# Attention and feed-forward block: query halves in the other order, maxima one to two steps into their own unit, unit 0's operands in blocks, 98-row scores

## The chip, the cores and the metric

One core of a Trainium2 chip. TensorE (PE), VectorE (DVE), ScalarE (ACT) and GpSimd (POOL) each run an instruction stream of their own and wait for each other on semaphores; transfers are issued from SyncE's queue (SP, queue q1) and from ScalarE's queue (ACTq, queue q10), and both run on the same 16 DMA engines. The metric is the device time in microseconds.

## What is computed

Two batch elements of 1024 tokens and 128 channels go through a modulated layer norm, a latent attention of 16 heads, a second modulated norm, and a feed-forward block that takes the better half of the tokens.

```python
qkv = x @ c_attn_w.T + c_attn_b
q, k, v = (heads(t) for t in jnp.split(qkv, 3, axis=2))          # 16 heads of 8
q_lat, k_lat, v_lat = q @ q2l_w.T + q2l_b, k @ kv2l_w.T + kv2l_b, v @ kv2l_w.T + kv2l_b   # 32 wide
q_lat, k_lat = rope(q_lat), rope(k_lat)
q_for_k = q_lat @ wqk_w.T + wqk_b
att = softmax(where(causal, einsum('bhql,bhkl->bhqk', q_for_k, k_lat) * 32 ** -0.5, -inf))
y = einsum('bhqk,bhkl->bhql', att, v_lat) @ l2o_w.T + l2o_b      # then output projection, gate, residual
# second norm, router scores, top 512 of 1024 tokens, gelu MLP, weighted scatter, gate, residual
```

## The kernel before

A **unit** is four heads of one batch element: 8 units (`NU`), each with 1024 queries and 1024 keys, in two halves of 512. `HALVES = [1, 0]` (L44) is the order of the query halves in a unit: the second half first. `CHUNKS` (L46) lists a unit's 12 steps: one step is one block of 128 keys against one half of the queries. Half 1 has 8 steps (the last four on the diagonal, 512, 384, 256 and 128 queries wide), half 0 has 4, all on the diagonal. Below, `c` is the step in a unit, `t` the unit.

In a step TensorE makes the transposed scores of two pairs of heads (`scores`, L1114), ScalarE takes their exponential from PSUM (`exps`, L459), GpSimd zeroes what lies above the diagonal (L650), and two steps later (`LAG`) TensorE multiplies by the values (`values`, L1126). The exponential needs each query's maximum. It is found on an earlier pass: `max_scores` (L1086) makes scores with the queries on the partitions, 38 items per unit (`MAXES`, L59), each at most 512 columns in one PSUM bank; VectorE reduces each (`row_max`, L800). After the last item of a half `row_minima` (L808) negates the maxima, TensorE turns them (`turn`, L1106), ScalarE copies them and issues a transfer of 16 KB (`turned`, L476) that puts them as two extra contraction rows (a high and a low part) into `stack`, so that the scores come out shifted. `scores` waits for that row (`row_in`) at the first step of each half (L1228).

`stack` (two buffers, one per unit in turn) holds queries and keys as three row blocks of 32 (high, low, high of each), 96 rows, and the shift rows at 96 and 97; the scores contract over all 128 partitions, so rows 98 to 127 are zeroed once, in buffer 0 by GpSimd (L595) and in buffer 1 by a 1 MB copy (L374). Each unit brings 12 blocks of 256 KB into `stack`: for each half three of keys, issued on SP's queue (`load_half`, L344), and three of queries, issued on ScalarE's queue (`load_queries`, L467; for units 0 and 1 on SP's queue). They wait until the scores that read the buffer's old content are made: half 1's last step (c = 7) for its keys and queries, half 0's (c = 11) for the others. The operands come from a preparation two units ahead: `load_s8` brings q and k rows from a scratch in HBM, `project` (TensorE), `projected` (ScalarE), `rotate` (GpSimd), `map_q` (TensorE), `q_high` and `k_high` (ScalarE), `q_low` (VectorE), `k_low` (GpSimd).

The order in each engine is written out. `plan(t)` (L105) deals the 38 maxima of unit t + 1 over the steps c = 1 to 11 of unit t by estimated costs, and places the preparation of unit t + 2 (`JOBS`). `turn` comes at the end of a step once the half's items are made. Maxima, preparation and turns take PSUM banks 4, 5 and 7 in turn, and wait for the reader of the bank's last content.

Ahead of unit 0 stand: the first norm and the projections of all tokens (to 34 us), the preparation of unit 0 (`FIRST`, L245), and a pass t = -1 in which all 38 maxima of unit 0, the preparation of unit 1 and small maps (`gates`, `output_map`, `rows`) run with no scores (from 56 to 96 us). What follows the attention is done in four blocks of 512 tokens, in the order `ORDER = [0, 1, 3, 2]`: the first two while units 6 and 7 run (`LATE`, L69), the other two at the end (`TAIL`, L74).

```python
MAXES = [(ph, i, part, j, max(1, min(G, 512 // max_width(i, part))))
         for ph, q in enumerate(HALVES) for part in range(q, -1, -1) for i in range(4 * q, 4 * q + 4)
         for j in range(0, G, max(1, min(G, 512 // max_width(i, part))))]
```

## Time and profile before

| | us |
|---|---|
| median of 3 runs | 482.93 (482.38 to 485.0) |
| profiled execution | 482.28 |
| its span, first to last instruction | 480.4 |
| TensorE busy | 399.3 (83%) |
| VectorE busy | 309.5 (64%) |
| ScalarE busy | 267.1 (56%) |
| GpSimd busy | 196.9 (41%) |

Busy shares are means over stages with different limits. Matmuls are pipelined: the time that one occupies overlaps the next, so the chain of waits, which shows when each releases the next, tells a matmul's price better than its duration. The granted clock of TensorE has two levels, 2.4 GHz (1.00) and 1.2 GHz (0.50); a stretch may be a mixture.

### The profile page before, as it was taken

To read this page: it belongs to the slowest core of one execution; us is meant where nothing else is said; L and a number is where in the kernel's file an instruction comes from. 1 tells how busy PE (TensorE), PEld (TensorE's weight loads), DVE (VectorE), ACT (ScalarE), POOL (GpSimd) and SP (SyncE) were. 2 spreads that over 40 slices of the span, in tenths; PEclk is the share of its full clock that TensorE was granted. 3 is DMA by queue.
4 is the path that set the end of the run, shared out by engine and by line. 5 is a ranking of instruction groups with operands and counts; after the bars stand their busy time and mean duration, and the time that the engine had idled before them with its cause. 6 is when DMAs were issued, how large, how long until landed. Compare 5 with 4: busy or idle time off the path is not lost.

```text
span 480.4 us, 7044 instructions
## 1 busy us (share of the span) xinstructions
PE 399.3 (83%) x2354; PEld 232.9 (48%) x2354; DVE 309.5 (64%) x671; ACT 267.1 (56%) x398; POOL 196.9 (41%) x184
## 2 busy tenths in 40 slices
PE   0884289669998998998999999899979888997695
PEld 0641145344455555454645545555544544365455
DVE  4776288917766784784777578477747770801786
ACT  2254026146667766666675666676555478844370
POOL 8000064336546478566646646464501110025620
PEclk9995556959999999999899999999999989999598
DMA  8169992994299179439907934980792000000011
GB/s 285 63 165 313 159 150 44 150 126 56 71 130 124 18 139 128 57 93 133 108 26 135 127 46 101 128 105 1 113 127 26 3 1 1 2 0 1 0 46 46
DMA packets 22819, 42.64 MB, mean 89 GB/s; under 512 B 2272, under 2 KB 7040, under 8 KB 22624
## 3 DMA queue, kind: packets, MB, share of 16 engines
q1 hardware_dynamic: 16464, 31.08, 37.4%
q10 hardware_dynamic: 6320, 11.11, 16.4%
q8 instruction: 20, 0.33, 0.3%
q14 instruction: 15, 0.12, 0.1%
HBM read 9.68 MB, written 5.24 MB: 31 GB/s over the span
## 4 chain that ended last, share of the span: by engine, by line
PE 55%; DMA 20%; DVE 13%; issue 5%; ACT 4%; SPq 2%; ACTq 0%; DVEq 0%
DMA stack<-parts 15%; PE ps L1097 14%; PE ps L1136 10%; PE ps L1122 10%; DVE pm L804 5%; PE ps L1083 3%; PE ps L1195 3%; PE ps L1186 3%; DMA s<-q_scratch 2%; PE ps L1077 2%; PE ps L1101 2%; DMA xs<-in_x 2%; SPq L352 1%; PE ps L1006 1%; DMA s<-stack 1%
## 5 line engine op out<-in xcount | busy, mean ns | idle before, releaser
L804 DVE TENSOR_REDUCE pm<-ps 128x1 f32<-128x512 f32 (+3 forms) x304 | 192.1, 659 | 94.7 <-PE ps L1101 72.2
L464 ACT ACTIVATE probs<-ps 128x1024 f32<-128x1024 f32 (+1 forms) x192 | 152.1, 811 | 85.4 <-PE ps L1122 85.0
L1097 PE MATMUL ps<-stack 96*128 96x512 f32 (+3 forms) x384 | 140.1, 413 | 31.8 <-DMA stack<-parts 18.1
L1122 PE MATMUL ps<-stack 128*128 128x512 f32 (+3 forms) x384 | 116.8, 390 | 2.5 <-ACT probs L464 2.0
L1097 PEld LDWEIGHTS ps<-stack 96*128 96x128 f32 x384 | 72.5, 203 | 95.1 <-issue 77.5
L607 POOL TENSOR_TENSOR rope<-rope,tables 128x512 f32<-128x512 f32 x56 | 71.3, 1280 | 104.3 <-ACT rope L440 104.2
L650 POOL TENSOR_SCALAR_AFFINE_SELECT probs<-probs 128x512 f32<-128x512 f32 x64 | 40.8, 637 | 148.0 <-ACT probs L464 148.0
L1136 PE MATMUL ps<-probs,vu 128*32 128x512 f32 (+3 forms) x768 | 81.9, 499 | 5.1 <-ACT oc L496 5.0
L1122 PEld LDWEIGHTS ps<-stack 128*128 128x128 f32 x384 | 68.3, 198 | 18.1 <-issue 8.5
L440 ACT ACTIVATE rope<-ps,consts 128x512 f32<-128x512 f32 x64 | 43.4, 687 | 30.7 <-PE ps L1077 30.6
L1101 PE MATMUL ps<-maskb,identb 128*128 128x128 bf16 (+2 forms) x176 | 47.8, 271 | 0.0
L609 POOL TENSOR_TENSOR rope<-rope 128x512 f32<-128x512 f32 x28 | 35.7, 1276 | 2.2
L1077 PE MATMUL ps<-s,wsplit 96*128 96x512 f32 x64 | 32.8, 527 | 2.0 <-DMA s<-q_scratch 1.2
L1101 PEld LDWEIGHTS ps<-maskb,identb 128*128 128x128 bf16 x176 | 18.1, 103 | 24.9 <-issue 19.0
L1136 PEld LDWEIGHTS ps<-probs,vu 128*32 128x32 f32 x768 | 15.6, 108 | 23.1 <-issue 10.8
L1083 PE MATMUL ps<-rope,weights 128*128 128x512 f32 x32 | 21.0, 744 | 5.5 <-DVE rope L932 5.5
L796 DVE SCALAR_TENSOR_TENSOR parts<-ps,bqk,parts 128x512 fp32r<-128x512 f32 x16 | 12.0, 750 | 14.7 <-ACT parts L448 14.7
L616 POOL TENSOR_TENSOR parts<-rope,parts 128x512 fp32r<-128x512 f32 x14 | 17.9, 1277 | 3.1 <-ACT parts L456 3.1
L1077 PEld LDWEIGHTS ps<-s,wsplit 96*128 96x128 f32 x64 | 14.3, 225 | 9.7 <-issue 6.9
L448 ACT ACTIVATE parts<-ps,bqk 128x512 fp32r<-128x512 f32 x16 | 11.0, 687 | 12.3 <-PE ps L1083 11.8
L839 DVE RECIPROCAL recd<-ps 128x16 f32<-128x16 f32 x16 | 4.0, 251 | 20.7 <-PE ps L1145 20.7
L1195 PEld LDWEIGHTS ps<-w2g,parts 128*128 128x128 f32 x128 | 14.6, 192 | 1.7 <-issue 1.7
(134 smaller groups left out, 369.8 us busy)
## 6 DMA issues: line engine op xcount, KB each, us to landing
stack<-parts SPq DMA_DIRECT2D x60, 256.0 KB, 10.4
stack<-parts ACTq DMA_DIRECT2D x36, 256.0 KB, 9.3
s<-q_scratch SPq DMA_DIRECT2D x21, 256.0 KB, 4.5
q_scratch<-stack SPq DMA_DIRECT2D x2, 2048.0 KB, 9.8
xs<-in_x SPq DMA_DIRECT2D x4, 256.0 KB, 7.8
tables<-in_tables SPq DMA_DIRECT2D x1, 1024.0 KB, 10.2
stack<-stack SPq DMA_DIRECT2D x1, 1024.0 KB, 16.9
out_x<-late SPq DMA_DIRECT2D x4, 256.0 KB, 2.3
```

The costliest lines, as they stand in the source:

```text
L440: nc.scalar.activation(rope[:, rot, rope_at(u, a, half)], ps[:, prep_bank(u, "proj", n), :], ACT.Identity, bias=bias).then_inc(proj_ev, 1)
L464: nc.scalar.activation(probs[:, c % RING, 2 * pair:2 * pair + 2, 0:w], E[pair][:, :, 0:w], ACT.Exp).then_inc(exp_done, 1)
L607: nc.gpsimd.tensor_tensor(r, r, table[:, n:n + 512], ALU.mult).then_inc(rope_step, 1)
L609: nc.gpsimd.tensor_tensor(rope[:, 0, n:n + 512], rope[:, 0, n:n + 512], rope[:, 1, n:n + 512], ALU.add).then_inc(rope_done, 1)
L650: nc.gpsimd.affine_select(out=p, in_=p, compare_op=ALU.is_ge, fill=0.0, base=0, pattern=[[0, G], [1, 128]], channel_multiplier=-1).then_in ...
L804: nc.vector.tensor_reduce(pm[v % 2][:, i // 4, i % 4, j:j + heads, part], ps[:, work(t, "max", m), 0:heads * w].rearrange("p (j n) -> p j ...
L1077: mm(bank_free("proj", n, u, bank=prep_bank(u, "proj", n)), wsplit[:, 2 * a + rot, :], s8[:, a, 512 * half:512 * half + 512], start=True, ...
L1083: mm(bank_free("wqk", ph, u, bank=prep_bank(u, "wqk", ph)), wqk, rope[:, 0, rope_at(u, 0, half)], start=True, stop=True).then_inc(wqk_mm, 1)
L1097: ins = mm(bank[:, j, :], st[0:SR, 0, i // 4, j0 + j, 128 * (i % 4):128 * (i % 4) + 128], st[0:SR, 1, part, j0 + j, 0:w], start=True, stop ...
L1101: ins = mm(bank[:, :, w - 128:w], identb[:], maskb[:].rearrange("p (o n) -> p o n", o=1).to_broadcast([128, heads, 128]), start=False, sto ...
L1122: ins = mm(E[pair][:, n, 0:w], st[:, 1, k // 4, j, 128 * (k % 4):128 * (k % 4) + 128], st[:, 0, q, j, off:512], start=True, stop=True)
L1136: ins = mm(O[32 * j:32 * j + 32, off:512], vu[t % 2][:, k, j, :], probs[:, c % RING, j, 0:w], start=(k == 0), stop=(c in LAST), skip_group ...
```

## The change

Four edits. (1) `HALVES = [0, 1]`: the half with four steps runs first in every unit, `ORDER` becomes `[0, 1, 2, 3]`, and the late work of block 2 moves from `TAIL` into unit 7. (2) One plan over all steps: the maxima of unit v run from step 3 of unit v - 1 to step 1 of unit v, part 0 (keys 0 to 511) ahead of part 1; those of unit 0's half 1 in its own steps 0 to 2. The pass t = -1 is replaced by a list `PRE` with the eleven maxima of unit 0's half 0. The turn of half 1 then falls on step 2 of its own unit, and its row is used from step 4 on. (3) Unit 0's operands are read in blocks of 512 tokens (`load_first_s8`), the scratch is written in four parts, and the first rotations read PSUM directly. (4) Scores contract over 98 rows, and no zero rows are written. Both halves of the keys now wait for the last score of the unit that used the buffer. Queries of unit u, half 0, are issued at steps 9 and 10 of unit u - 2; half 1 at steps 1 and 2 of unit u - 1.

```diff
-HALVES = [1, 0]
+HALVES = [0, 1]
...
-         for ph, q in enumerate(HALVES) for part in range(q, -1, -1) for i in range(4 * q, 4 * q + 4)
+         for ph, q in enumerate(HALVES) for part in range(q + 1) for i in range(4 * q, 4 * q + 4)
...
+LATE = {...
+        (NU - 1, 6): [("f2", 0)], (NU - 1, 7): [("f2", 1)], (NU - 1, 8): [("yT", 2)], (NU - 1, 9): [("x1", 2)],
+        (NU - 1, 10): [("z", 2), ("weights", 0)], (NU - 1, 11): [("zT", 2), ("router", 2)]}
+TAIL = [("norm", 1), ("rank", 0), ("yT", 3), ("x1", 3), ("f1", 2), ("z", 3), ("fin", 0), ("fin", 1), ("zT", 3),
+        ("router", 3), ("gelu", 2), ("f2", 2), ("compare", 1), ("f1", 3), ("gelu", 3), ("weights", 1), ("f2", 3),
+        ("rank", 1), ("fin", 2), ("fin", 3)]
...
+SHIFT = {2: 3}
+PREP = [(2, 0, "proj", 0), (2, 1, "proj", 1), (3, 0, "proj", 2), (3, 1, "proj", 3), (5, 0, "wqk", 0), (5, 1, "proj", 4),
+        (6, 0, "proj", 5), (6, 1, "wqk", 1), (7, 0, "proj", 6), (7, 1, "proj", 7)]
...
+QUERIES_AT = {}
+for _u in range(1, NU):
+    _at = {0: [(1, 0), (1, 1), (2, 0)], 1: [(4, 1), (5, 0), (5, 1)]} if _u == 1 else \
+        {0: [(9, 1), (10, 0), (10, 1)], 1: [(13, 1), (14, 0), (14, 1)]}
+    for _ph in range(2):
+        for _s, (_c, _p) in enumerate(_at[_ph]):
+            QUERIES_AT[(0 if _u == 1 else NC * (_u - 2)) + _c, _p] = (_u, _ph, _s)
+
+MAX_AT = {0: (0, 2), 1: (5, 13), **{v: (NC * (v - 1) + 3, NC * v + 1) for v in range(2, NU)}}
...
+                if m + 1 in NM_END:
+                    turns.setdefault(g + 1, []).append(("turn", NM_END.index(m + 1), v))
...
+        for left, rest in ((4, [("scores", 0, t)]), (3, [JOBS.get((g, 0))] + [("scores", 1, t)]),
+                           (2, turns.get(g, []) + [("values", 0, t)]), (1, [JOBS.get((g, 1))] + norm)):
...
+PRE = [("max", m, 0) for m in range(NM_END[0])] + [("turn", 0, 0)] + [("proj", n, 1) for n in EARLY_PROJ[:4]]
...
+            def load_first_s8(half):
+                n = slice(512 * half, 512 * half + 512)
+                sp.wait_ge(qkH_done, 2 * half + 2)
+                sp.wait_ge(qkL_done, 2 * half + 2)
+                for s, part in enumerate((0, 1, 0)):
+                    sp.dma_start(s8[s * 32:(s + 1) * 32, :, n].bitcast(F32),
+                                 q8[0:32, part::2, n].bitcast(F32)).then_inc(first_s8[half], 16)
...
+            def load_keys(u, half):
+                n = slice(512 * half, 512 * half + 512)
+                sp.wait_ge(kH_done, 2 * u + half + 1)
+                sp.wait_ge(kL_done, 2 * u + half + 1)
                 if u >= 2:
-                    sp.wait_ge(score_mm, 2 * (NC * (u - 2) + LAST[ph] + 1))
+                    sp.wait_ge(score_mm, 2 * NC * (u - 1))
                 for s, part in enumerate((2, 2, 3)):
                     sp.dma_start(stack[u % 2][s * 32:(s + 1) * 32, 1, half].bitcast(F32),
                                  parts[:, part, n].bitcast(F32)).then_inc(keys_in[half], 16)
...
+            load_first_s8(0)
+            store_q8(0)
+            load_first_s8(1)
+            for i in range(1, QD):
+                store_q8(i)
+            load_keys(0, 0)
...
+            for u in range(2, NU):
+                if u + 1 < NU:
+                    load_s8(u + 1)
                 for half in HALVES:
+                    load_keys(u, half)
...
+                            if (g, n) in QUERIES_AT:
+                                load_queries(*QUERIES_AT[g, n])
...
-                    ins = mm(E[pair][:, n, 0:w], st[:, 1, k // 4, j, 128 * (k % 4):128 * (k % 4) + 128],
-                             st[:, 0, q, j, off:512], start=True, stop=True)
+                    ins = mm(E[pair][:, n, 0:w], st[0:SR + 2, 1, k // 4, j, 128 * (k % 4):128 * (k % 4) + 128],
+                             st[0:SR + 2, 0, q, j, off:512], start=True, stop=True)
...
                 for rot, table in ((0, cosT), (1, sinT)):
-                    dve.wait_ge(proj_ev, proj_count(0, PROJ.index((a, half, rot))))
-                    r = rope[:, rot, rope_at(0, a, half)]
-                    ins = nc.vector.tensor_tensor(r, r, table[:, n:n + 512], ALU.mult)
-                then(ins)
+                    i = PROJ.index((a, half, rot))
+                    dve.wait_ge(proj_mm, proj_count(0, i))
+                    ins = nc.vector.scalar_tensor_tensor(out=rope[:, rot, rope_at(0, a, half)],
+                                                         in0=ps[:, BANK["proj", i, 0], :],
+                                                         scalar=cols[:, QB + 2 * a + rot:QB + 2 * a + rot + 1],
+                                                         in1=table[:, n:n + 512], op0=ALU.add, op1=ALU.mult)
...
                 for c in range(NC):
+                    if c in (0, LAST[0] + 1):
                         pe.wait_ge(row_in[HALVES[CHUNKS[c][0]]], 16 * (t + 1))
```

With this plan a middle unit t reads, in the order of TensorE (s: a pair's scores, m: a maximum of unit t, m': of unit t + 1, p and wqk: preparation of unit t + 2, v: values):

```
step 0  m m s m s m v          step 1  m s m s v            step 2  s p s turn(half 1) v p
step 3  m' s m' p s m' v p norm        step 4  wait for the row of half 1, then m' s m' s m' v m'
```

On ScalarE's queue the blocks of half 1's queries of unit t + 1 go out behind the exponentials of step 1 (second pair) and step 2 (both pairs); the row of half 1 behind them, at step 2.

## Rows read from the trace of the kernel before

**Rows 1.** Busy time by stage: start:end, length, engines, granted clock, DMA share, GB/s

```profile
34.05:56.20 22.15, 6.99 (x12) 3.02 (x12) 11.16 (x19) 7.25 (x12) 0.00 (x0) 0.56 1.05 260
56.20:96.20 40.00, 31.58 (x99) 19.27 (x99) 31.92 (x64) 13.77 (x29) 17.73 (x14) 0.67 0.76 122
96.20:142.20 46.00, 39.98 (x216) 23.22 (x217) 27.80 (x49) 27.90 (x39) 22.31 (x22) 0.87 0.68 95
...
183.30:223.90 40.60, 38.22 (x237) 21.32 (x238) 28.29 (x52) 27.10 (x40) 26.09 (x25) 1.00 0.69 98
...
348.50:394.70 46.20, 39.55 (x249) 22.77 (x249) 32.14 (x78) 26.77 (x36) 5.06 (x9) 0.96 0.33 40
...
440.50:480.40 39.90, 28.00 (x256) 20.23 (x256) 28.29 (x85) 14.10 (x21) 14.66 (x12) 0.83 0.09 28
```

**Rows 2.** Timeline of TensorE where unit 2 begins: start, us, instruction, idle before

```profile
183.28 0.70 PE L1122 MATMUL ps<-stack 128*128 128x512 f32 x2
...
186.95 0.66 PE L1097 MATMUL ps<-stack 96*128 96x128 f32 x4 [1.06 <-DMA stack<-parts]
```

**Rows 3.** Chain of waits in unit 2: start, us until the next, what

```profile
193.20 0.91 PE ps L1083 x2
...
194.88 1.00 PE ps L1136 x8
...
196.38 0.29 PE ps L1077
196.66 0.23 PE ps L1097
196.90 0.48 PE ps L1122 x2
```

**Rows 4.** Timeline around the start of the maxima and of the loop

```profile
40.94 0.68 DVE L937 TENSOR_TENSOR parts<-rope,parts 128x512 fp32r<-128x512 f32 x1
...
56.26 1.09 PE L1097 MATMUL ps<-stack 96*128 96x128 f32 x4 [9.67 <-DMA stack<-parts]
...
96.19 1.19 PE L1122 MATMUL ps<-stack 128*128 128x512 f32 x2 [0.39 <-ACT nmT L482]
```

**Rows 5.** Groups by line, VectorE, 183.3 to 223.9 us: busy us, mean ns

```profile
L804 DVE TENSOR_REDUCE pm<-ps 128x1 f32<-128x512 f32 (+3 forms) x38 | 24.1, 659 | 10.5 <-PE ps L1101 7.8 <-PE ps L1097 2.1
```

**Rows 6.** Transfers issued in 130.4 to 159.2 us: count, KB each, median us to landing

```profile
stack<-parts ACTq DMA_DIRECT2D x6, 256.0 KB, 9.0
stack<-parts SPq DMA_DIRECT2D x6, 256.0 KB, 9.3
```

**Rows 7.** Busy time in the stretch in which these blocks move (columns as in the first group)

```profile
134.00:159.00 25.00, 23.09 (x152) 12.76 (x151) 15.78 (x30) 17.89 (x26) 13.12 (x13) 1.00 0.96 118
```

**Rows 8.** Timelines of the two queues: issue of shift rows, and of key blocks

```profile
96.12 0.63 ACTq L488 DMA_DIRECT2D stack<-nmT  x1
...
173.52 0.67 ACTq L488 DMA_DIRECT2D stack<-nmT  x1
...
174.25 10.43 SPq L352 DMA_DIRECT2D stack<-parts  x6
...
183.82 0.66 ACTq L488 DMA_DIRECT2D stack<-nmT  x1
```

**Rows 9.** Transfers moving in 174.5:175.5, 183.8:190.9 and 191:194.4; a row's packets have 512 B

```profile
DMA packets 38, 0.02 MB, mean 25 GB/s; under 512 B 2, under 2 KB 34, under 8 KB 38
...
DMA packets 481, 0.89 MB, mean 126 GB/s; under 512 B 48, under 2 KB 48, under 8 KB 480
...
DMA packets 263, 0.43 MB, mean 127 GB/s; under 512 B 29, under 2 KB 61, under 8 KB 263
```

**Rows 10.** Transfers moving in 97:106.2, then q10 in 106.2:111.4: packets, MB, share

```profile
DMA packets 634, 1.16 MB, mean 126 GB/s; under 512 B 66, under 2 KB 66, under 8 KB 634
...
q1 hardware_dynamic: 634, 1.16, 106.2%
...
q10 hardware_dynamic: 32, 0.02, 4.1%
```

**Rows 11.** Busy time behind a wait of TensorE (columns as in the first group)

```profile
99.10:103.40 4.30, 0.00 (x0) 0.01 (x1) 0.00 (x0) 2.06 (x3) 3.35 (x3) 0.50 1.06 126
103.40:108.80 5.40, 5.38 (x19) 4.29 (x19) 2.05 (x3) 2.05 (x3) 0.87 (x2) 0.52 1.06 124
```

**Rows 12.** Timeline of the tail: the copy that begins the last compare

```profile
462.52 0.17 DVE L851 COPY scol<-ps 128x8 f32<-128x8 f32 x1 [2.06 <-PE ps L1179]
```

More of the change, by code:

```diff
@@ L96 @@
-KH_STEP = {5: 1, 7: 0}
-KL_STEP = {6: 1, 8: 0}
-STEP_COST, COPY_COST, HIGH_COST, JOB_COST, LATE_COST, BEFORE_COST, MAX_COST = 400, 600, 600, 650, 800, 2000, 90
-def plan(t):
-    prep, first = t + 2 < NU, FIRST_MAX if t >= 0 else 0
-    act = [(G * w + STEP_COST + COPY_COST * (c in COPY_STEP) if t >= 0 else BEFORE_COST) +
-           HIGH_COST * (c in KH_STEP and prep) +
-           JOB_COST * sum(JOBS.get((c, p), ("norm", 0))[0] != "norm" and prep for p in range(2)) +
-           LATE_COST * len(LATE.get((t, c), ())) for c, (_, _, _, _, w) in enumerate(CHUNKS)]
-    cost = [max_width(i, part) * n + MAX_COST for _, i, part, _, n in MAXES]
-    steps, m, at, phases = [], 0, 0, 0
-    for c in range(NC):
-        mine = []
-        while m < NM and c >= first and at + cost[m] / 2 < sum(cost) * sum(act[first:c + 1]) / sum(act[first:]):
-            at += cost[m]
-            mine.append(("max", m))
-            m += 1
-        order = []
-        for left, rest in ((4, [("scores", 0)]), (3, [JOBS.get((c, 0)), ("scores", 1)]),
-                           (2, [("values", 0)]), (1, [JOBS.get((c, 1))])):
+EARLY_PROJ = [0, 1, 4, 5, 2, 3, 6, 7]
@@ L1032, in _, with bank_free @@
             last = {}
[L1034 to L1036 removed]
+            def bank_free(kind, n, u, bank=None):
+                bank = BANK[kind, n, u] if bank is None else bank
                 content_read(bank)
@@ new lines, in _ @@
+            output_map()
+            pe.wait_ge(memsets, 9)
+            for kind, n, u in PRE:
+                if kind == "max":
+                    max_scores(u, n)
+                elif kind == "turn":
+                    for r in range(3):
+                        rows(r)
+                    turn(u, n)
+                else:
+                    project(u, n)
+            pe.wait_ge(bc_done, 3)
+            pe.wait_ge(wo_done, 1)
+            for t in range(NU):
+                if t < 2:
+                    pe.wait_ge(key_ones, t + 1)
+                for c in range(NC):
+                    if c in (0, LAST[0] + 1):
```

430 lines of the change are left out of this document (210 added, 220 removed).

## The prediction

> **What bounds the kernel now.** I read the busy time by stage first [rows 1], then the timeline of TensorE at a unit's start [rows 2], the chain of waits [rows 3], and last the views of the transfers [rows 6 to 10]. In a middle unit TensorE is busy for 38.2 of 40.6 us at full clock, VectorE for 28.3 and ScalarE for 27.1: TensorE is the bound, and 2.4 us per unit is all that better order could give back. The one wait in it that is not another engine's is 1.06 us for key blocks [rows 2]. The other losses lie at the ends: in 34 to 56.2 us TensorE works 7.0 of 22.2 us, waiting for unit 0's operands, and in 56.2 to 96.2 us it runs unit 0's maxima with no scores beside them, at a mean clock of 0.67. From here on T0 is the start of a unit's step 0.
>
> The transfers are nearly as full as TensorE. A unit brings twelve blocks of 256 KB into `stack` (6 of keys, 6 of queries), and they move at 118 GB/s over 134 to 159 us, with the DMA engines at 0.96 [rows 6, 7]; over 97 to 106.2 us with nothing else it is 1.16 MB in 9.2 us, 126 GB/s [rows 10]. One block takes 256 KB / 126 GB/s = 2.1 us, twelve take 25 us of a unit's 41.
>
> **Start of the loop.** Scores now wait for half 0 of unit 0 alone. Before, the first half's operands were complete at 41.6 us and its first maxima began at 56.26 us, after 9.67 us of waiting for the blocks [rows 4]. By blocks of x the reads start earlier and the scratch stores, which stood ahead of them, end earlier; rotating straight out of PSUM drops a ScalarE hop but keeps VectorE's three steps. I take 1.5 us for all of it (bounds 0 and 3): maxima at 54.7 us, that is 41.5, 0.9 us to the first packet, six blocks x 2.1. Eleven reductions x 0.66 [rows 5] plus 1.6 us to the first end at about 63.5, minima and three broadcast matmuls at half clock (5 us, by the wqk matmuls' 0.9 at full clock [rows 3] doubled) bring the turn to 69, copy and the row transfer add 3.5: scores start at 72.5 us instead of 96.19 [rows 4], 24 us earlier.
>
> **Unit 0.** Of its 38 maxima 27 now sit in its steps 0 to 2. VectorE needs 27 x 0.66 = 18 us for them [rows 5], with a scores' share of PE beside, part of it at half clock (the clock granted in 99.1 to 108.8 us was 0.5, after waits, until TensorE had run on [rows 11]); minima, turn and row follow, so step 4 starts some 26 us after the start, at 98.5. Steps 4 to 11 hold 28.5 us of TensorE work (27 as below, and four projections and a wqk more), plus 4 us for late blocks and the clock. Unit 0 ends at 131 us, against 142.2 [rows 1]: **-11 us**. So half of the early start is given back at once; bounds -16 and -6.
>
> **Units 1 to 6, where it is decided.** Three edits meet. With half 1 last, both halves of the keys are read until the unit's last score, so both halves of the next keys (six blocks, SP) can only be issued at T0 - 1; before, three of them went 9 us ahead of T0 (174.25 against 183.28 [rows 2, 8]). The queries of half 0 (three blocks, ScalarE's queue) go at steps 9 and 10, about T0 - 5 to T0 - 3, those of half 1 (three blocks, the same queue) at steps 1 and 2. And because the maxima reach to step 1 of their own unit, the shift row of half 1 is turned at step 2, and issued on ScalarE's queue as the next thing after those three blocks, at about T0 + 9.7; TensorE waits for it at the head of step 4. Behind that wait stand all scores, values and maxima of steps 4 to 11, and behind them the exponentials and reductions.
>
> When does the row land? Before it had slack of most of a unit. Two rows show what 16 KB do: issued at 173.52 [rows 8] all its 32 packets of 512 B moved within 174.5 to 175.5 [rows 9], the queues being empty; issued at 183.82 with one block ahead of it in its queue and others beside, none moved before 190.9, all by 194.4 [rows 9]. In the new order twelve blocks stand before it. They begin to move at T0 - 3.3 and need 25 us: the row lands at **T0 + 21.5**. Lower bound T0 + 14 (ScalarE's queue always first: its three last blocks from T0 + 7 on), upper T0 + 23.
>
> When does TensorE want it? Steps 0 to 3 hold, by pieces of the chain [rows 3] (a pair of 512-wide scores 0.48, values of a 512-wide chunk 1.0 and narrower ones by width, a 512-wide maximum 0.23, masked ones 0.36, a projection 0.29): 3.1 + 2.0 + 2.5 + 3.8 = 11.4 us. At step 3 the first maximum of the next unit asks for key blocks that land at T0 + 9 to T0 + 11 instead of T0 + 7.6: 2 us, inside the same wait. From the row on, 38.2 - 11.4, some 27 us of TensorE work remain, 0.7 of waits for reductions, and the half clock after an idle of 8 us: in 103.4 to 108.8 us, after 4.3 us idle, 5.4 us passed at 0.52 [rows 11], which costs half of it, 2.7; I take 0.8 (0 to 2.7), since the drop may come in some units only. A unit: 21.5 + 27 + 0.7 + 0.8 = 50 us. Before, units 1 to 5 took (348.5 - 142.2) / 5 = 41.3 and unit 6, which already loses time among the late steps, 46.2 [rows 1]. Five x 8.7 and 7.5 in unit 6 (no preparation in it, its late waits stay): **+51 us**.
>
> Here a rule speaks against the wait. In the trace the row issued at 96.12 [rows 8], alone in its queue, had no packet moving while the other queue moved 634; its 32 came after 106.2 [rows 10]. The Trainium skill ("DMA: Bandwidth & Descriptors", Queues, rings and completion order) says that each DMA engine takes turns between the queues it has work for, a packet from each. By that rule a row pays little for the other queue's blocks, and only its own queue's three count; the time would be near that of rival B. These 10 us in the trace disagree with it.
>
> **Unit 7 and the tail.** No blocks are loading, so the row of half 1 is in time. Nine maxima (3.3 us) and block 2's yT, x1, zT and router (3.2) move into the unit; of the sum, 1.5 falls into waits: **+5 us** (0 to 7). The tail loses block 2's chain, but the last compare (10 us of VectorE from 462.5 on [rows 12]) sets its end, and on TensorE `compare 1` now stands behind f2 of block 2, which waits for its gelus: norm, rank, yT, x1, z, zT, router, gelu and f2 come to 22 us after the last values, as the 22 before. **-0.5** (-5 to +1).
>
> **The rest at nothing.** 98 contraction rows in place of 128 leave columns and so TensorE's time as it is (96-row and 128-row matmuls stand beside each other at 0.23 and 0.24 [rows 3]); the 1 MB copy of zero rows goes, hidden in both. The GpSimd moves (rotations a step later, memset of two rows) have the slack of the wait; without that cover up to 1 us a unit.
>
> **The sum** is made on the profiled execution: span 480.4, run 482.28, 1.9 around it; the median is 482.93, 0.65 above. 480.4 - 11 + 51 + 5 - 0.5 = 524.9; + 1.9 + 0.65, so I forecast **528 us**.
>
> **The rivals.** A, above: the row of half 1 comes after all twelve blocks. Chance 0.68; 508 to 546 by its bounds (units 47.5 to 52, and those of unit 0).
> B: ScalarE's queue is served first, the row lands at T0 + 15 to T0 + 17: units of 44.5, 6 x 3.2 = 19, so 480.4 - 11 + 19 + 4.5 + 2.5 = 495. Chance 0.13. For it: blocks of the two queues alternated, 9.0 and 9.3 us to landing [rows 6]; against it, [rows 10].
> C, the other side: the row goes out before the blocks, in 3 us, as at 173.52. Step 4 then waits for T0 + 12.7, and step 6 for the half 1 queries: units of 41.7, +2 for the six; 480.4 - 11 + 2 + 4.5 + 2.5 = 478 us, 1% faster (469 with the best of unit 0 and the tail). It holds as long as the row lands before T0 + 13.5. Chance 0.16.
> D: the start doesn't come early, because unit 0's own row waits behind half 1's blocks too: up to 6 us on A, 0.03.
>
> **How the numbers follow.** The likeliest is A, 528. The range must leave out no more than 2 in 10: it takes A with its bounds and most of B, 492 to 546; C is left out. A measurement of this kernel can tell about 0.5% from no change: faster by more 0.13 (most of C), within 0.06 (C's slow end and B's fast one), slower 0.81 (the rest).
>
> **What would show it.** In the profile after: first scores at 70 to 75 us; unit 0 ends at 126 to 136; units 1 to 6 some 50 us apart, each with one idle of TensorE of 5 to 9 us ahead of step 4's first scores or maxima, released by the row's transfer, with the DMA engines at 0.95 or more until then; VectorE and ScalarE idle with it; clock 0.5 behind it. Unit 7 has none. If TensorE's idle there is below 2 us, or row packets move before T0 + 13, A is wrong; if the wait is there and units are under 46, B is right. If unit 0 ends after 140, the start was mis-sized.

## The result: 596.0 us against 482.9, slower by more than forecast

| | before | after |
|---|---|---|
| median, same chip | 482.86 us | 596.03 us (594.9 to 600.7) |
| ratio | | 1.232 (95%: 1.226 to 1.238) |
| profiled span | 480.4 us | 593.1 us |
| mean granted clock of TensorE | 0.919 | 0.806 |
| first scores to unit 1's first scores | 96.2 to 142.2 us | 71.6 to 140.0 us |
| units 1 to 6, each | 40.6 to 46.2 us | 57.8 to 59.1 us |
| unit 7 and tail | 85.7 us | 103.4 us |

The forecast was 528 us, with a range up to 546: the direction and the wait were right, the size was not. First the page of the kernel after, its rows for TensorE, the clock and the transfers, in 40 slices of 14.8 us:

```profile
PE   1855898998389858984898589878975988898864
...
PEclk9995666599598967997799579967985799979678
DMA  8299464706902970296039503940293000000011
```

From the tenth slice on one pattern returns in each middle unit: the transfers full, then TensorE low, then the clock low while TensorE is busy and no transfer runs. Busy time by stage, with the columns of [rows 1]: the start, unit 0, a middle unit, unit 6, unit 7, the tail.

```profile
56.20:71.50 15.30, 13.05 (x30) 6.51 (x30) 7.31 (x17) 4.96 (x9) 2.24 (x2) 0.61 0.65 102
71.50:139.50 68.00, 63.06 (x250) 35.58 (x248) 39.97 (x69) 32.13 (x47) 31.56 (x30) 0.69 0.47 72
...
197.30:255.90 58.60, 47.14 (x243) 24.74 (x236) 29.66 (x51) 27.72 (x41) 25.94 (x25) 0.83 0.49 69
...
430.00:489.00 59.00, 46.28 (x246) 25.75 (x242) 31.26 (x74) 26.92 (x36) 6.54 (x11) 0.77 0.36 44
489.00:545.00 56.00, 47.74 (x291) 28.27 (x288) 21.84 (x63) 32.88 (x46) 4.92 (x8) 0.94 0.00 1
545.00:593.10 48.10, 32.17 (x259) 22.50 (x257) 24.23 (x71) 13.68 (x20) 15.75 (x13) 0.73 0.08 23
```

VectorE, ScalarE and GpSimd do in a unit what they did before (29.7, 27.7 and 25.9 us against 28.3, 27.1 and 26.1 [rows 1]). TensorE is busy 9 us longer with the same work, at clock 0.83, and idle 11.5 us instead of 2.4. The view of waits over the whole kernel names the idle: total, times, longest.

```profile
PE ps L1117 <- DMA stack<-nmT: 32.3, 5, 8.0
PE ps L1117 <- DMA stack<-parts: 19.9, 7, 8.9
```

Unit 3 in detail, from its first score to the next unit's, in busy time:

```profile
255.90:269.80 13.90, 12.14 (x86) 6.80 (x80) 7.32 (x14) 8.50 (x15) 8.59 (x10) 1.00 1.06 126
269.80:277.70 7.90, 0.00 (x0) 0.00 (x0) 0.50 (x2) 0.20 (x1) 6.72 (x6) 0.75 0.83 105
277.70:287.40 9.70, 9.66 (x30) 5.27 (x31) 3.61 (x6) 3.29 (x4) 0.00 (x0) 0.50 0.00 0
287.40:294.20 6.80, 5.23 (x26) 2.67 (x24) 6.03 (x11) 4.40 (x7) 1.28 (x1) 1.00 0.00 0
294.20:297.60 3.40, 3.40 (x11) 1.04 (x11) 1.18 (x2) 0.97 (x2) 2.53 (x2) 0.50 0.04 12
297.60:314.00 16.40, 15.36 (x93) 8.26 (x91) 10.98 (x19) 10.44 (x15) 6.95 (x8) 1.00 0.41 87
```

and its timeline of TensorE, where the idle before an instruction stands in brackets:

```profile
269.11 0.60 PE L1165 MATMUL ps<-consts,oc 128*128 128x128 f32 x4
277.74 0.69 PE L1117 MATMUL ps<-stack 96*128 96x384 f32 x1 [8.02 <-DMA stack<-nmT]
...
292.33 0.47 PE L1117 MATMUL ps<-stack 96*128 96x512 f32 x1 [1.15 <-DVE pm L820]
...
299.91 0.47 PE L1117 MATMUL ps<-stack 96*128 96x512 f32 x1 [0.71 <-DVE parts L812]
```

The issues on the two queues beside it (the blocks of half 1's queries, then the row):

```profile
255.56 4.21 SPq L367 DMA_DIRECT2D stack<-parts  x6
...
260.95 0.55 ACTq L489 DMA_DIRECT2D stack<-parts  x1
261.75 0.56 ACTq L489 DMA_DIRECT2D stack<-parts  x1
262.75 0.55 ACTq L489 DMA_DIRECT2D stack<-parts  x1
...
264.37 0.66 ACTq L504 DMA_DIRECT2D stack<-nmT  x1
```

T0 is 255.9: the row goes out at T0 + 8.5, TensorE stops at T0 + 13.9, the row releases it at T0 + 21.8, and 36.3 us more pass until the next T0. Of these, 9.7 us directly behind the wait and 3.4 us behind a short idle of 1.15 us run at half clock with TensorE busy throughout.

### The profile page after: what moved, and what is told of

It is laid out like the page before. It is cut to its first block and busy times, and to the rows that moved or that the text cites. A ratio compares the mean times of both kernels' runs of the same rounds, so it can differ in the third digit from the quotient of the medians.

```text
span 593.1 us, 7109 instructions
## 1 busy us (share of the span) xinstructions
PE 463.6 (78%) x2354; PEld 261.1 (44%) x2354; DVE 311.4 (52%) x671; ACT 268.0 (45%) x392; POOL 192.3 (32%) x184
## 5 line engine op out<-in xcount | busy, mean ns | idle before, releaser
L1117 PE MATMUL ps<-stack 96*128 96x512 f32 (+3 forms) x384 | 155.7, 459 | 68.9 <-DMA stack<-nmT 32.3
L1117 PEld LDWEIGHTS ps<-stack 96*128 96x128 f32 x384 | 82.6, 232 | 145.4 <-issue 86.1
L1142 PE MATMUL ps<-stack 98*128 98x512 f32 (+3 forms) x384 | 128.7, 428 | 3.7 <-ACT probs L477 2.0
L1156 PE MATMUL ps<-probs,vu 128*32 128x512 f32 (+3 forms) x768 | 97.1, 584 | 3.8 <-ACT oc L512 3.8
L1142 PEld LDWEIGHTS ps<-stack 98*128 98x128 f32 x384 | 75.8, 224 | 22.0 <-ACT probs L477 7.7
L454 ACT ACTIVATE rope<-ps,consts 128x512 f32<-128x512 f32 x56 | 38.2, 688 | 49.6 <-PE ps L1097 47.9
L1121 PE MATMUL ps<-maskb,identb 128*128 128x128 bf16 (+2 forms) x176 | 54.1, 307 | 0.0
L1103 PE MATMUL ps<-rope,weights 128*128 128x512 f32 x32 | 25.5, 891 | 6.3 <-DVE rope L956 6.2
L1156 PEld LDWEIGHTS ps<-probs,vu 128*32 128x32 f32 x768 | 16.6, 116 | 23.6 <-issue 14.0
L1215 PE MATMUL ps<-w2g,parts 128*128 128x128 f32 x128 | 19.9, 328 | 6.0 <-issue 5.3
L1215 PEld LDWEIGHTS ps<-w2g,parts 128*128 128x128 f32 x128 | 19.2, 241 | 9.5 <-issue 8.5
L1097 PEld LDWEIGHTS ps<-s,wsplit 96*128 96x128 f32 x64 | 13.9, 220 | 21.2 <-issue 20.7
```

Of the source, the lines that this page charges most:

```text
L454: nc.scalar.activation(rope[:, rot, rope_at(u, a, half)], ps[:, BANK["proj", n, u], :], ACT.Identity, bias=bias).then_inc(proj_ev, 1)
L1097: mm(bank_free("proj", n, u), wsplit[:, 2 * a + rot, :], s8[:, a, 512 * half:512 * half + 512], start=True, stop=True).then_inc(proj_mm, 1)
L1117: ins = mm(bank[:, j, :], st[0:SR, 0, i // 4, j0 + j, 128 * (i % 4):128 * (i % 4) + 128], st[0:SR, 1, part, j0 + j, 0:w], start=True, stop ...
L1121: ins = mm(bank[:, :, w - 128:w], identb[:], maskb[:].rearrange("p (o n) -> p o n", o=1).to_broadcast([128, heads, 128]), start=False, sto ...
L1142: ins = mm(E[pair][:, n, 0:w], st[0:SR + 2, 1, k // 4, j, 128 * (k % 4):128 * (k % 4) + 128], st[0:SR + 2, 0, q, j, off:512], start=True, ...
L1156: ins = mm(O[32 * j:32 * j + 32, off:512], vu[t % 2][:, k, j, :], probs[:, c % RING, j, 0:w], start=(k == 0), stop=(c in LAST), skip_group ...
```

## The experiments

Two theories of the half clock were set against each other first. **I**: it is the price of the idle ahead of step 4. **K**: it comes of the 98 rows. Beside them stands the queue: is the row late because of the blocks? Unless more are named, a time is that of one run; the median of the kernel before on the same chips is 483 to 486 us. Unit 0 took 61.6 to 72.2 us in the runs whose edit leaves TensorE's work in it as it is, so a difference of a few us between two whole times says little, and the readings go by the stretch that an edit touches.

### 1. 128 rows again, in the kernel after

```diff
-                    ins = mm(E[pair][:, n, 0:w], st[0:SR + 2, 1, k // 4, j, 128 * (k % 4):128 * (k % 4) + 128],
-                             st[0:SR + 2, 0, q, j, off:512], start=True, stop=True)
+                    ins = mm(E[pair][:, n, 0:w], st[:, 1, k // 4, j, 128 * (k % 4):128 * (k % 4) + 128],
+                             st[:, 0, q, j, off:512], start=True, stop=True)
...
```

Further lines zero rows 98 to 127 first.

> The kernel after, with one part undone: scores contract over all 128 rows again (rows 98 to 127 of buffer 0 are zeroed by GpSimd at the start, those of buffer 1 by a copy of 0.96 MB in unit 0). Theory I, idle: TensorE's half clock in the kernel after (some 235 us of its span against 78 before) comes from the idle of 8 us ahead of step 4 of each unit; then the rows change nothing: 590 to 600 us, half clock still over 200 us. Theory K, rows: the clock is lost because the scores work on 98 rows and not on 128 (in unit 0 it fell at 79.2 us with no idle of TensorE before it); then half clock is left only behind the waits for the row, some 5 us in each of six units and little in unit 0: units of 50 us, unit 0 ends near 131, in all 520 to 545 us.

587.4 us; half clock still 194 us of the span (231 in the kernel after), both a little below what theory I allowed. Unit 3's stretch behind the row:

```profile
279.30:289.30 10.00, 9.99 (x30) 5.57 (x31) 3.62 (x6) 3.62 (x4) 0.00 (x0) 0.50 0.00 0
```

Ten us at half clock, as with 98 rows. K does not hold in the middle units. (The fall at 79.2 us in unit 0, from which K took its start, was not quite without idle: short idles of TensorE, 0.43 and several times 0.13 us, stand at 76.9 to 79.3 us.)

### 2. 98 rows, in the kernel before

```diff
-                    ins = mm(E[pair][:, n, 0:w], st[:, 1, k // 4, j, 128 * (k % 4):128 * (k % 4) + 128],
-                             st[:, 0, q, j, off:512], start=True, stop=True)
+                    ins = mm(E[pair][:, n, 0:w], st[0:SR + 2, 1, k // 4, j, 128 * (k % 4):128 * (k % 4) + 128],
+                             st[0:SR + 2, 0, q, j, off:512], start=True, stop=True)
```

> The kernel before, with one edit: scores contract over 98 rows (the zero rows are still written, nobody reads them). No wait moves. Theory I: within 1 us of the kernel before, 482 to 484 us. Theory K: TensorE's clock falls in the middle units, where it is nearly always busy; between 15 and 100 us more, with half-clock stretches in units 1 to 5, where the kernel before has 3.4 us in all.

485.2 us, beside 485.9 of the kernel before. Unit 2, to be compared with the row of [rows 1] for the same stretch:

```profile
183.00:223.50 40.50, 38.18 (x238) 21.29 (x236) 28.17 (x52) 27.07 (x40) 25.99 (x25) 1.00 0.69 99
```

The same busy time, the same clock. Fewer rows cost nothing where nothing else makes the clock fall; what is left of K is at most the 9 us of the first run, and the clock varies by more than that from one run to the next (unit 0 has 41 us at half clock in the kernel after, and 15 in run 7). It is not shown.

### 3. The row ahead of half 1's blocks

```diff
-        {0: [(9, 1), (10, 0), (10, 1)], 1: [(13, 1), (14, 0), (14, 1)]}
+        {0: [(9, 1), (10, 0), (10, 1)], 1: [(15, 0), (15, 1), (16, 0)]}
...
+                if u >= 2 and half:
+                    sp.wait_ge(queries_in[1], 48 * (u + 1))
```

> The kernel after, with the order of the transfers changed: half 1's queries of the next unit are issued in steps 3 and 4, behind the row, and half 1's keys behind those queries. Six blocks then stand ahead of the row and not twelve; they move from T0 - 3.3 to T0 + 9.3, and the row, issued at about T0 + 8.5, should land by T0 + 11. If the row waited behind the queue of blocks, TensorE's idle ahead of step 4 goes from 8 us to under 1.5. Theory I: with the idle the half clock goes too, units of 42 to 44, in all 490 to 510 us. Theory K: the idle goes but half clock stays in all units, 530 to 560 us. If the row's lateness had another cause than the blocks, the idle stays and the time with it, 590 us.

537.7 us, 58 less. In unit 3 (T0 at 240.0) the issue of the row, then the only wait of TensorE for a transfer:

```profile
248.10 0.66 ACTq L506 DMA_DIRECT2D stack<-nmT  x1
```

```profile
249.43 0.66 PE L1119 MATMUL ps<-stack 96*128 96x128 f32 x4 [0.89 <-DMA stack<-parts]
```

The row landed at 250.4, 2.3 us after its issue, and nothing waits for it; units 2 to 5 take 44.9 to 47.9 us. Ten to fourteen us in each of units 2 to 6 hang on the place of six blocks in the queues. The theories' times both missed: 28 us above I, and inside K's range for a reason that K doesn't have.

### 4. Both edits

> The two edits together: 128 rows, and the row ahead of half 1's blocks. Theory K and the queue: no wait for the row and no half clock in the middle units, which take 41 to 43 us each; unit 0 ends near 131 instead of 142, and the whole takes 468 to 485 us, about the kernel before or 2% faster. Theory I: as row first alone, 490 to 510.

528.1 us (four runs, 518.2 to 533.6, with mean clocks of 0.908 to 0.866). The sum of the two edits at the length that theory K gave, 468 to 485, did not come. It has one middle unit without any half clock, unit 5:

```profile
339.00:382.00 43.00, 38.94 (x235) 21.10 (x234) 28.80 (x51) 27.27 (x40) 22.17 (x22) 1.00 0.52 74
```

So the new order itself, with no wait for the row and at full clock, takes 43 us where the old one takes 40.6 [rows 1]. It is idle for 4.1 us instead of 2.4; the longest idles are 1.2 us for a reduction, 0.9 for keys, 0.7 for an operand half and 0.5 for a copy. The steps show what the half clock adds in the kernel after (us from one step's first exponential to the next step's):

| step | 0 | 1 | 2 | 3 | 4 | 5 | 6 | 7 | 8 | 9 | 10 | 11 | sum of 4 to 11 |
|---|---|---|---|---|---|---|---|---|---|---|---|---|---|
| after, unit 3 | 2.9 | 1.5 | 5.1 | 12.8 | 5.3 | 6.2 | 8.3 | 5.7 | 2.7 | 3.0 | 2.5 | 2.0 | 35.7 |
| both edits, unit 5 | 2.9 | 1.5 | 4.7 | 3.7 | 2.9 | 5.0 | 6.7 | 5.7 | 2.7 | 3.0 | 2.5 | 2.0 | 30.5 |

9.5 us of wait in steps 2 and 3, 5.2 us more in steps 4 to 6, where the half clock lies. The runs whose middle units hold the same work agree on how a unit adds up: TensorE's busy time, less half of the part of it at half clock, is 38.3 to 39.5 us in every one of units 1 to 5 of the kernel after and of runs 1, 3, 4, 7, 8, 9 and 12. What differs between them is the idle and the half clock.

### 5. TensorE kept busy while it waits

The wait stays, the idle goes.

```diff
+                    if c == LAST[0] + 1 and 1 <= t <= NU - 2:
+                        pe.wait_ge(exp_done, 2 * NC * t + 2 * (c - 1) + 1)
+                        for _ in range(8):
+                            mm(E[0][:, 0, :], wqk, tables[:, 0:512], start=True, stop=True)
                     if c in (0, LAST[0] + 1):
                         pe.wait_ge(row_in[HALVES[CHUNKS[c][0]]], 16 * (t + 1))
```

> The kernel after; in units 1 to 6 TensorE makes eight matmuls that nobody needs (128 rows, 512 columns, single precision, into the bank that the next scores overwrite) between step 3 and the wait for half 1's row. A single such matmul takes 0.9 us at full clock [the maps of q in rows 3], so they fill some 7 of the 8 us of the wait; the row comes no earlier. Theory I: the half clock behind the wait (9.8 us in unit 3, 277.7 to 287.5) is the price of the idle; with TensorE busy in it the granted clock stays 1.0 or is back at once, each unit takes 4 to 5 us less, 560 to 572 us in all. Rival W: the clock stays low because of what TensorE runs behind the wait (maxima on 96 rows, narrow values), and not because of the idle; then the half clock behind the wait stays and the time is 588 us or more.

578.1 us, 18 less although work was added. Units 2 to 6 fell from 291.8 us together to 274.8, their half clock from 109 us to 41. Unit 1 became 8.5 us longer: its wait is of another kind (at step 3, for keys), so the filler came on top. Some 8 us of the gain were won before unit 1's first exponential, where the edit adds nothing: they are scatter. In unit 3 (unit starts at 254.2) the filler, the first maximum behind it, and then the busy time behind the row:

```profile
270.54 7.03 PE L1257 MATMUL ps<-tables,weights 128*128 128x512 f32 x16
277.01 0.74 PE L1117 MATMUL ps<-stack 96*128 96x384 f32 x1
```

```profile
278.40:287.50 9.10, 7.84 (x44) 4.10 (x43) 7.14 (x14) 6.42 (x8) 1.28 (x1) 1.00 0.01 2
```

At 1.00 from the row on: the work up to the next wait for a reduction took 9.5 us (277.0 to 286.5) instead of 13.4 (277.7 to 291.2). The half clock behind the wait is the price of the idle, 3.9 us here. Theory I holds for this stretch; its 560 to 572 was missed because of unit 1 and because half clock behind the short idles stayed.

### 6. Maxima that end in the unit before

```diff
-MAX_AT = {0: (0, 2), 1: (5, 13), **{v: (NC * (v - 1) + 3, NC * v + 1) for v in range(2, NU)}}
+MAX_AT = {0: (0, 2), 1: (5, 10), **{v: (NC * (v - 1) + 3, NC * v - 2) for v in range(2, NU)}}
```

> The kernel after, with one part undone: the maxima of unit v end in step 10 of unit v - 1 (unit 1's too), so half 1's row is turned in step 11 of the unit before, and is issued on ScalarE's queue ahead of half 1's queries and about when the keys are issued. If the row was late because twelve blocks stand ahead of it, it now has at most three to five and lands before T0 + 10; the idle ahead of step 4 goes, as with the row first: 530 to 545 us. Its maxima are packed into eight steps in place of eleven, which may cost up to 2 us a unit in waits for VectorE. If the wait at step 4 stays, the blocks are not the cause: 585 us or more.

558.7 us. The wait for the row is gone in the middle units (in the one that starts at 310.9 it was issued at 308.6, ahead of half 1's six blocks, and landed at 317.5, with the last of the blocks issued before it), but they take 48.4 to 51.7 us, some 4 us more than with the row first; unit 0 took 76 us. Unit 3:

```profile
261.00:310.40 49.40, 43.14 (x238) 22.56 (x238) 28.75 (x51) 27.44 (x40) 25.23 (x24) 0.94 0.56 84
```

So undoing either half of the pairing cures the wait: the maxima that reach into their own unit, or the blocks ahead of the row. Of the 4 us, some 2 are idle (6.3 us in this row, 4.1 in the units with the row first), which is what was allowed for the packing; the rest is half clock and busy time, and its cause stays open.

### 7. The row on a queue of its own

```diff
+                if ph == 1:
+                    return
                 act.dma_start(stack[v % 2][SR:SR + 2, 0, half].bitcast(F32).rearrange("p j n -> p (j n)"),
                               nmT[half]).then_inc(row_in[half], 16)
...
+            def row_out(v):
+                pool.wait_ge(nmT_done, 2 * v + 2)
...
+                pool.dma_start(stack[v % 2][SR:SR + 2, 0, 1].bitcast(F32).rearrange("p j n -> p (j n)"),
+                               nmT[1]).then_inc(row_in[1], 16)
...
```

> The kernel after; half 1's row is issued from GpSimd's queue, where no other transfer stands, and not behind the three blocks on ScalarE's queue; twelve blocks are still issued before it on the two other queues. If only the blocks of its own queue hold a transfer up (each engine takes turns between the queues, as in rival B), the row lands within 4 us of its issue, by T0 + 13, the idle ahead of step 4 falls below 2 us, and the time is that of the row first, 530 to 545 us. If the row comes after everything that was issued before it on any queue, as [rows 10] and the forecast have it, it lands at T0 + 20 or later, the idle stays at 7 us or more, and the time at 585 to 600 us.

590.6 us. Unit 3, the issue on GpSimd's queue and the wait of TensorE that it ends:

```profile
266.40 0.64 POOL L648 DMA_DIRECT2D stack<-nmT  x1
```

```profile
279.19 0.69 PE L1129 MATMUL ps<-stack 96*128 96x384 f32 x1 [7.87 <-DMA stack<-nmT]
```

Alone on a third queue, the row still landed at 279.1, 12.7 us after its issue and within 0.5 us of the last of the twelve blocks issued before it on the other two; none of its packets moved before 276.1. The third queue by itself is not slow: in unit 7, where no blocks move, the same issue landed after 2.5 us. In these runs a transfer comes after what was issued before it, on whichever queue. The rule of the Trainium skill ("DMA: Bandwidth & Descriptors", Queues, rings and completion order), that an engine takes turns between the queues it has work for, would have had it land at about T0 + 13; this run disagrees, as [rows 10] did. Why turns were not taken here is open. What cures is fewer bytes issued ahead (3, 6), and not another queue.

### 8. Block 2's late work back in the tail

```diff
-        (NU - 1, 6): [("f2", 0)], (NU - 1, 7): [("f2", 1)], (NU - 1, 8): [("yT", 2)], (NU - 1, 9): [("x1", 2)],
-        (NU - 1, 10): [("z", 2), ("weights", 0)], (NU - 1, 11): [("zT", 2), ("router", 2)]}
...
+        (NU - 1, 6): [("f2", 0)], (NU - 1, 7): [("f2", 1)], (NU - 1, 11): [("weights", 0)]}
...
```

`TAIL` becomes that of the kernel before.

> The kernel after, with one part undone: yT, x1, norm, zT and router of block 2 go back from unit 7 into the tail, with the tail in the order of the kernel before. The forecast had the move at +3.2 us in unit 7 and a few us less in the tail. If that is its size, unit 7 is 2 to 4 us shorter than in the kernel after and the tail 2 to 5 us longer: 592 to 600 us in all. If the late work is what makes unit 7 ten us longer (54 us from its first to its last exponential against 42 before), unit 7 falls to 46 us or less and the whole to 585 us.

581.0 us. Unit 7 is 4.0 us shorter from its first to the end of its last exponential (50.8 against 54.8; 43.2 in the kernel before), as allowed; the tail from there on is not longer but 5.6 us shorter. These 9.6 us are the edit's; most of the other 5 were won before unit 1, where it changes nothing. The tail of the kernel after, then of this one:

```profile
545.30:593.10 47.80, 31.87 (x257) 22.42 (x256) 24.23 (x71) 13.43 (x19) 15.75 (x13) 0.73 0.08 23
```

```profile
537.00:579.30 42.30, 30.64 (x276) 21.28 (x268) 28.27 (x85) 14.18 (x22) 15.81 (x13) 0.79 0.08 26
```

VectorE's timeline says why: in the kernel after, the copy that begins the last compare stands behind block 2's f2,

```profile
575.21 0.69 DVE L926 TENSOR_TENSOR late<-ps,bc 128x512 f32<-128x512 f32 x1 [9.77 <-PE ps L1215]
575.82 0.16 DVE L867 COPY scol<-ps 128x8 f32<-128x8 f32 x1
```

and waits 9.8 us for it; with block 2 in the tail it begins 24.7 us after the last exponential instead of 30.6 (23.2 in the kernel before, [rows 12]):

```profile
561.69 0.17 DVE L867 COPY scol<-ps 128x8 f32<-128x8 f32 x1 [3.69 <-PE ps L1199]
```

### 9. All maxima of unit 0 first

```diff
-MAX_AT = {0: (0, 2), 1: (5, 13), **{v: (NC * (v - 1) + 3, NC * v + 1) for v in range(2, NU)}}
+MAX_AT = {1: (5, 13), **{v: (NC * (v - 1) + 3, NC * v + 1) for v in range(2, NU)}}
...
+    [("max", m, 0) for m in range(NM_END[0], NM)] + [("turn", 1, 0)] + [("proj", n, 1) for n in EARLY_PROJ[:4]]
...
```

> The kernel after, with one part undone: all 38 maxima of unit 0 run before its first scores. The forecast says that half of the early start is given back in unit 0 by the 27 maxima that stand in its steps 0 to 2. So scores start about 20 us later, at 90 to 96 us; unit 0 is 15 to 22 us shorter than the 68 us of the kernel after, and unit 1 starts within 5 us of where it does there, 136 to 146 us. If the maxima in its first steps are free beside the scores, unit 0 keeps its 60 us or more and unit 1 starts at 152 us or later. Middle units as in the kernel after, 57 to 59 us: 590 to 600 us in all, or 605 to 620.

605.6 us. The first exponential comes 17.6 us later, unit 0 takes 57.6 us (first exponential to first exponential) instead of 68.1, and unit 1 starts 7 us later: 60% of the early start is given back in unit 0. That lies between the two cases: unit 0 is 10.5 us shorter and not 15 to 22, and the whole time is at the near edge of the other case. Unit 0's row suggests a reason:

```profile
90.00:147.00 57.00, 51.97 (x208) 27.85 (x208) 23.63 (x40) 30.99 (x46) 31.42 (x30) 0.67 0.60 87
```

It has fewer matmuls than the kernel after's unit 0, and yet a clock of 0.67.

### 10 and 11. Half 1 first again

The order of the halves undone with what hangs on it (late work, keys freed by each half's last score, maxima in steps 1 to 11 of the unit before); the start and the 98 rows kept. The second of the two also has the preparation in the steps of the kernel before.

```diff
-HALVES = [0, 1]
+HALVES = [1, 0]
...
-MAX_AT = {0: (0, 2), 1: (5, 13), **{v: (NC * (v - 1) + 3, NC * v + 1) for v in range(2, NU)}}
+MAX_AT = {0: (0, 3), 1: (4, 11), 2: (NC + 3, 2 * NC - 1), **{v: (NC * (v - 1) + 1, NC * v - 1) for v in range(3, NU)}}
```

> The kernel after with the order of the halves undone and what hangs on it (half 1 first, ORDER and the late work as before, keys of each half freed by that half's last score, maxima of unit v in steps 1 to 11 of unit v - 1 again); kept are the start in blocks, the list ahead of unit 0 (now half 1's 27 maxima, with half 0's eleven in unit 0's first steps), and 98 rows. My theory: the row that is needed within the unit, half 0's at step 8, has 28 us; no wait in units 1 to 6, which take 41 to 42 us as before, no half clock in them; scores start at 82 to 88 us against 96, unit 0 takes 50 to 55 us against 46: 474 to 482 us in all. Rival: 98 rows and the new plan's packing alone cost clock in the middle units: 495 to 530 us.

572.1 us (four runs), ratio 1.184 (1.176 to 1.192), far from the 474 to 482 expected. No unit waits for a row any more, but the key blocks now come late. Around step 1 of unit 3:

```profile
264.50:275.00 10.50, 2.33 (x17) 1.26 (x15) 1.07 (x4) 2.07 (x3) 4.16 (x4) 0.78 1.05 126
275.00:287.50 12.50, 12.50 (x47) 7.32 (x47) 5.10 (x9) 5.26 (x6) 1.27 (x1) 0.50 0.50 88
```

A wait of 8.2 us for blocks, and 13 us of half clock behind it: the same picture with another releaser.

```diff
-PREP = [(2, 0, "proj", 0), (2, 1, "proj", 1), (3, 0, "proj", 2), ...
+PREP = [(0, 0, "proj", 0), (0, 1, "proj", 1), (1, 0, "proj", 2), ...
```

> The kernel with half 1 first again, as the earlier run of that name, but with the preparation of unit t + 2 in the steps of the kernel before, so that the key blocks are issued some 4 to 8 us earlier (there TensorE waited 8.2 us in each middle unit for key blocks at step 1, and half clock lay behind it). Theory: an idle of several us, whatever it waits for, costs its length and half a dozen us of clock; without it the middle units take 41 to 43 us at clock 1.0, and the whole 480 to 510 us, unit 0 and 1 taking 115 to 130 us together since unit 1's blocks come late there too. Rival: 98 rows and the early start leave the middle units at 48 us or more also without a wait for blocks.

543.6 us (four runs), ratio 1.125 (1.119 to 1.131), a miss by 34 us at the near end. Unit 0, unit 2 and unit 4:

```profile
88.00:167.00 79.00, 59.63 (x246) 33.25 (x245) 37.23 (x65) 33.19 (x47) 37.12 (x34) 0.72 0.49 73
...
216.50:260.00 43.50, 39.99 (x237) 22.64 (x238) 30.22 (x54) 27.47 (x40) 26.36 (x25) 0.96 0.57 87
...
305.00:354.50 49.50, 44.44 (x239) 25.05 (x239) 28.66 (x51) 27.57 (x40) 22.72 (x22) 0.86 0.52 82
```

Unit 2 comes near the old length; units 3 to 5 still wait 3.5 to 4.1 us for keys at step 1 (unit 6 is idle there for 4.3 us), and 3.4 to 13.7 us of half clock lie around each wait. What still makes these keys late was not found. Unit 0 takes 79 us; by the plan, unit 1's preparation and blocks have only unit 0 to happen in with the early start, where the kernel before had the pass ahead of it, but this was not tested. The order of the halves is thus one way to make transfers late, not the only one in this change; the rival of run 11 is not settled, since no middle unit was without a wait for keys.

### 12. Row first, and block 2 in the tail

> Two single edits on the kernel after, put together: the row ahead of half 1's blocks (537.7 us alone) and block 2's late work back in the tail (581.0 us alone, against 596.0). If the two places where they act are separate, the gains add: 537.7 - 15.0 = 523 us, 518 to 530, units 2 to 5 at 43 to 48 us, and the tail some 42 us from the last exponentials against 48.7 in the kernel after. Still 8% above the kernel before: unit 0 at 65 to 72 us, unit 1 at 52 to 55 and the middle units' 2 to 5 us each are left. If the tail's gain was the clock's scatter and no order, 532 us or more.

520.5 us (four runs), ratio 1.078 (1.071 to 1.086): the two gains add (58.3 and 15.0 of 596.0 give 522.7), so closely in part by chance, since run 3 had lost 6 us in unit 7 (61.3 us, 24 of them at half clock, against 54.8 in the kernel after). No run came under the kernel before. The profiled run, 514.4 us, is 32 us longer than it: 17 lie in units 2 to 6 (44.1 to 49.5 us each), 12 in unit 1 (53.4), 7 in unit 7 and the tail, and at unit 1's first exponential it is 4 us ahead, since unit 0 (68.7) gives back most of the early start.

## Why the prediction was right and wrong

**Right: the mechanism and its place.** Rival A happened as told. The row of half 1 was reckoned for T0 + 21.5 and in unit 3 released TensorE at T0 + 21.8; twelve blocks at 126 GB/s set that time, the row first took the wait away, and a queue of its own did not. Units 2 to 6 waited 3.9 to 8.0 us for it. Unit 1 reached the same length by the wait for key blocks at step 3, 8.9 us, which the forecast had put at 2 and inside the other. C fell because the row does go out behind the blocks, B because queues don't matter (7). Steps 0 to 3 were nearly right: 13.9 us, of which 1.07 wait for keys and 0.6 for the minima, where 11.4 of work and 2 of wait were put down. Scores started at 71.6 us, 72.5 forecast, in part by luck: the turn came at 65.8 and not at 69, and 5.8 us passed behind it where 3.5 were put.

**Wrong: the half clock behind the wait, "0.8 (0 to 2.7)".** This is the step that failed. The bound of 2.7 came from one stretch, 5.4 us at 0.52 behind 4.3 us of idle [rows 11], and the value was cut below it, "since the drop may come in some units only". It came in every unit with the wait, and the stretch behind the row lasted 9.0 to 9.7 us in units 2 to 5 and 16.6 in unit 6. Short idles, for which no half clock was put at all, added stretches of 3.4 us and more. Unit 3 from the row on took 36.3 us and not 28.5. By its rows above, TensorE is busy for 33.7 us of them, 13.1 at half clock: at full clock that is the 27 us of the forecast. So the half clock costs 6.5 us where 0.8 was put (run 5 won 3.9 of them back), and 2.6 us are idle where 0.7 was put. Units 1 to 6, in the kernel after and before:

```profile
139.50:489.00 349.50, 279.37 (x1426) 149.36 (x1426) 180.07 (x331) 165.96 (x238) 130.58 (x128) 0.81 0.46 64
142.20:394.70 252.50, 232.88 (x1432) 131.01 (x1430) 174.36 (x333) 162.46 (x236) 125.60 (x123) 0.99 0.61 84
```

They are 97 us longer, 51 forecast: 50.5 us more of idle, and 46.5 us more of busy time for the same work at a lower clock. The forecast had 46 and 4.8. The wait was sized well; the clock was short by 42 of the 68 us missed.

The trace of the kernel before had a row that spoke for more, behind its wait of 9.67 us [rows 4]:

```profile
56.20:81.30 25.10, 21.11 (x55) 13.25 (x56) 18.31 (x36) 9.35 (x21) 11.38 (x9) 0.50 0.78 122
```

There TensorE worked 21 us at half clock; the prediction saw this stretch only mixed with the next, as 0.67 [rows 1]. In the stretch that it took the clock had been at half since 94.9 us, ahead of the wait, so its 5.4 us were the end of a longer one.

**Wrong in the same way: unit 0**, 131 forecast, 139.5 found. The row of its half 1 released TensorE at 100.7 (98.5 forecast). Behind it:

```profile
96.30:107.00 10.70, 9.11 (x34) 4.71 (x26) 2.11 (x3) 3.28 (x5) 5.03 (x5) 0.50 0.38 88
107.00:120.20 13.20, 13.20 (x48) 7.24 (x47) 6.78 (x13) 6.73 (x9) 5.09 (x4) 0.50 0.79 100
120.20:139.50 19.30, 17.94 (x100) 9.50 (x98) 13.67 (x23) 11.99 (x19) 8.55 (x9) 1.00 0.24 49
```

19.5 of the 38.8 us left ran at half clock with TensorE busy, which costs 9.7, an estimate, where 4 were put down for clock and blocks together; the 28.5 us of work were nearly right. In run 5, with the same work in unit 0, only 22 us of it were at half clock instead of 41, and it took 61.6 us instead of 68.1. But less half clock did not always make it shorter: in run 7 it had 15 us of it and took 67.4, with idles of 4.4 and 4.2 us that the kernel after does not have. What sets the clock in unit 0 from run to run was not found.

**Wrong: unit 7 and the tail**, 4.5 us forecast, 17.7 found. Moving block 2's chain was put at no change in the tail, "22 after the last values, as the 22 before"; it cost 5.6 us there, since the last compare waits for block 2's f2, which itself comes after 4.5 us of idle and takes 6.3 us, most of it at half clock (8). Unit 7 is 11.6 us longer from its first to its last exponential. Block 2 is 4.0 of them (8), where 3.2 were put, and the maxima in steps 0 and 1 are about 4: without them (6) these steps take 5.0 us and not 9.0. The rest lies in steps 6 and 7, beside f2 of blocks 0 and 1; some 3 us of it go with the clock, since step 6 takes 7.0 us instead of 9.9 in run 4, whose unit 7 has no half clock.

**"The rest at nothing"** held for 98 rows (2); the copy of zero rows and the GpSimd moves were not tested by themselves. The sum's largest fault was thus not in an edit but in a rate: nearly all of TensorE's work was priced at full clock, and the change creates idle in every unit.

## What to carry to other kernels

When a change makes a busy engine wait, price the wait and then the work behind it at the clock that the trace grants after an idle, in every unit and not in some; here that second part, 46.5 us over units 1 to 6, was nearly as large as the added idle, 50.5. A small transfer on which the next stage hangs waited, in these runs, for what was issued before it on all queues together: count those bytes, and issue the rest behind it. And an earlier start can be given back at once: of 24.6 us, 2.2 were left at unit 1's first scores, and in every run with this start unit 0 took 58 to 79 us where it had taken 45.
